# Attention stage of a three-part block: the value product a step later, jobs regrouped, normalisation in pieces, and three score banks with two for exp

### What does this kernel compute?

```
x = x + 0.5 * ffn(layernorm(x))          # x: 32 x 512 x 256, fp32
x = x + attn(layernorm(x))               # attn(x) itself returns x + out
x = x + 0.5 * ffn(layernorm(x))

def attn(x):                             # 16 heads of 16, window +-128, not causal
    q, k, v = split(x @ w_in.T + b_in)
    scores = (q @ k.T) / 4, outside the window -1e30
    ctx = softmax(scores) @ v
    return x + ctx @ w_out.T + b_out

def ffn(h):                              # shared SwiGLU + top-1 of 32 routed SwiGLU experts
    return shared(h) + grouped(h * sigmoid(max logit))
```

### What does the change do?

`sum_v` of a step is issued in the middle of the following step, between the first and the second pair of uses. In TensorE's order the jobs of place "a" come right behind it and those of place "b" at the end of the step; most jobs stand at "b" now. ScalarE does the "b" jobs of the step before and the "a" jobs of this one between its first two exponentials and the others, and copies the context bank after all of them. VectorE does the same between its maxima. psS has three banks and psT two, where it was two and three; `masked` has three buffers. VectorE's statistics and scaling of the batch two ahead are spread over steps 11, 12, 14 and 15.

```diff
@@ -1184,7 +1184,7 @@
         vare = sb("vare", [P, J])
         rstd = sb("rstd", [P, J])
         neg_half = sb("neg_half", [P, J])
-        masked = [sb(f"masked{v}", [P, 4 * P]) for v in range(2)]
+        masked = [sb(f"masked{v}", [P, 4 * P]) for v in range(3)]
         nmax = [sb(f"nmax{v}", [P, P]) for v in range(2)]
         mT_hi = [sb(f"mT_hi{v}", [QUAD * J, P], F32R) for v in range(2)]
         mT_lo = [sb(f"mT_lo{v}", [QUAD * J, P], F32R) for v in range(2)]
@@ -1275,8 +1275,9 @@
                 for n in (0, 2):
                     dve.tensor_scalar(bqk[:, n:n + 1], bqk_raw[:, n:n + 1], SCALE, None, ALU.mult)
 
-        psT = [ps(f"psT{v}", [P, 512]) for v in range(3)]
-        psS = [ps(f"psS{v}", [P, 512]) for v in range(2)]
+        S_BANKS, T_BANKS = 3, 2
+        psT = [ps(f"psT{v}", [P, 512]) for v in range(T_BANKS)]
+        psS = [ps(f"psS{v}", [P, 512]) for v in range(S_BANKS)]
         psC = ps("psC", [P, 512])
         psM = [ps(f"psM{v}", [P, 512]) for v in range(2)]
 
@@ -1329,12 +1330,12 @@
         dve_passed = sem("dve_passed")
 
 
-        SLOTS = [(0, "a", "m", 1, 0), (0, "b", "x", 0, 1), (1, "a", "c", 3, -1), (1, "b", "x", 1, 1),
-                 (2, "a", "p", 0, 1), (3, "a", "p", 1, 1),
-                 (4, "a", "m", 2, 0), (4, "b", "t", 0, -1), (5, "a", "c", 0, 0), (5, "b", "t", 1, -1),
-                 (6, "a", "o", 0, -1), (7, "a", "o", 1, -1),
-                 (8, "a", "m", 3, 0), (8, "b", "p", 2, 1), (9, "a", "c", 1, 0), (9, "b", "p", 3, 1),
-                 (10, "a", "v", 0, 1), (11, "a", "v", 1, 1), (12, "a", "m", 0, 1), (13, "a", "c", 2, 0)]
+        SLOTS = [(0, "a", "m", 1, 0), (0, "b", "x", 0, 1), (0, "b", "x", 1, 1), (1, "b", "c", 3, -1),
+                 (2, "b", "p", 0, 1), (3, "b", "p", 1, 1),
+                 (4, "a", "m", 2, 0), (4, "b", "t", 0, -1), (4, "b", "t", 1, -1), (5, "b", "c", 0, 0),
+                 (6, "b", "o", 0, -1), (7, "b", "o", 1, -1),
+                 (8, "a", "m", 3, 0), (8, "b", "p", 2, 1), (9, "b", "c", 1, 0), (10, "b", "p", 3, 1),
+                 (11, "b", "v", 0, 1), (12, "a", "m", 0, 1), (13, "b", "c", 2, 0), (14, "b", "v", 1, 1)]
         AHEAD = [("x", 0), ("x", 1), ("p", 0), ("p", 1), ("p", 2), ("p", 3), ("v", 0), ("v", 1)]
 
         def jobs(b):
@@ -1544,7 +1545,7 @@
                         act.wait_ge(t_ps, use(b, g, t, i) + 1)
                         if i == 0 and positive(step(b, g, t) - 3):
                             act.wait_ge(pv_ok, step(b, g, t) - 3)
-                        bank = psT[(USE_AT[t] + i) % 3]
+                        bank = psT[(USE_AT[t] + i) % T_BANKS]
                         if USES[t] == 2:
                             act.activation(probT[t][:, 2 * i:2 * i + 2, 0:2 * P], bank[:].rearrange("p (h q) -> p h q", h=2),
                                            ACT.Exp).then_inc(ex_ok, 1)
@@ -1565,16 +1566,14 @@
                             t_ = (t + 1) % J
                             uses = range(USES[t_]) if within(b_) else range(0)
                             exps(b_, g_, t_, uses[0:2])
+                            for one in jobs_of(b, J * g + t - 1, "b") + jobs_of(b, J * g + t, "a"):
+                                job(*one)
+                            exps(b_, g_, t_, uses[2:])
                             if t == 0:
                                 if g > 0:
                                     take_context(b, g - 1)
                                 elif positive(b):
                                     take_context(b - 1, QUADS - 1)
-                            for one in jobs_of(b, J * g + t, "a"):
-                                job(*one)
-                            exps(b_, g_, t_, uses[2:])
-                            for one in jobs_of(b, J * g + t, "b"):
-                                job(*one)
 
                 for at, (kind, n) in enumerate(AHEAD):
                     job(kind, n, 0, at % 2)
@@ -1587,11 +1586,14 @@
 
             @block.vector
             def _(dve):
-                def norm(b):
-                    dve.wait_ge(x_ok, J * b + J)
-                    for j in range(J):
+                def look(b, pieces):
+                    dve.wait_ge(x_ok, J * b + pieces[-1] + 1)
+                    for j in pieces:
                         last = dve.bn_stats(stats[:, j, :], x[:, j, :])
-                    last.then_inc(stat_ok, 1)
+                    return last
+
+                def norm(b, pieces):
+                    look(b, pieces).then_inc(stat_ok, 1)
                     dve.wait_ge(stat_ok, 2 * b + 1)
                     hold(dve, dve_passed)
                     for j in range(J):
@@ -1600,14 +1602,16 @@
                     dve.wait_ge(stat_ok, 2 * b + 2)
                     dve.tensor_scalar(vare[:], mv[:, :, 1], EPS, None, ALU.add).then_inc(vare_ok, 1)
 
-                def scale(b):
-                    dve.wait_ge(rstd_ok, b + 1)
-                    if positive(b):
-                        dve.wait_ge(x_ps, KD * b)
-                        dve.wait_ge(sum_ok, J * b)
-                    for j in range(J):
+                def scale(b, pieces):
+                    if pieces[0] == 0:
+                        dve.wait_ge(rstd_ok, b + 1)
+                        if positive(b):
+                            dve.wait_ge(x_ps, KD * b)
+                            dve.wait_ge(sum_ok, J * b)
+                    for j in pieces:
                         last = dve.tensor_scalar(xn[:, j, :], x[:, j, :], mv[:, j, 0:1], rstd[:, j:j + 1], ALU.subtract, ALU.mult)
-                    last.then_inc(xn_ok, 1)
+                    if pieces[-1] == J - 1:
+                        last.then_inc(xn_ok, 1)
 
                 def job(kind, n, b, bank, v):
 
@@ -1666,8 +1670,8 @@
                         at = 1 if t == 0 else 0
                         for n, head in enumerate(heads(t, i)):
                             last = dve.tensor_tensor_reduce(
-                                masked[(USE_AT[t] + i) % 2][:, n * 2 * P:n * 2 * P + w].rearrange("p (a c) -> p a c", c=P),
-                                psS[(USE_AT[t] + i) % 2][:, n * 2 * P:n * 2 * P + w].rearrange("p (a c) -> p a c", c=P),
+                                masked[(USE_AT[t] + i) % S_BANKS][:, n * 2 * P:n * 2 * P + w].rearrange("p (a c) -> p a c", c=P),
+                                psS[(USE_AT[t] + i) % S_BANKS][:, n * 2 * P:n * 2 * P + w].rearrange("p (a c) -> p a c", c=P),
                                 beyond[:, at:at + WIDE[t], :], 1.0, -3e38, ALU.add, ALU.max,
                                 nmax[g % 2][:, J * head + t:J * head + t + 1])
                         last.then_inc(mx_ok, 1)
@@ -1688,19 +1692,25 @@
                             uses = range(USES[t]) if within(b_) else range(0)
                             maxima(b_, g_, t, uses[0:2])
                             jobs_at(st - 1, "b")
+                            jobs_at(st, "a")
                             maxima(b_, g_, t, uses[2:])
-                            jobs_at(st, "a")
-                            if st == 12 and within(b + 2):
-                                norm(b + 2)
-                            if st == 14 and within(b + 2):
-                                scale(b + 2)
-
-                norm(0)
-                scale(0)
+                            if within(b + 2):
+                                if st == 11:
+                                    look(b + 2, (0, 1))
+                                elif st == 12:
+                                    norm(b + 2, (2, 3))
+                                elif st == 14:
+                                    scale(b + 2, (0, 1))
+                                elif st == 15:
+                                    scale(b + 2, (2, 3))
+
+                every = tuple(range(J))
+                norm(0, every)
+                scale(0, every)
                 for at, (kind, n) in enumerate(AHEAD):
                     job(kind, n, 0, at % 2, 0)
-                norm(1)
-                scale(1)
+                norm(1, every)
+                scale(1, every)
                 for g in range(2):
                     for t in range(J):
                         maxima(0, g, t, range(USES[t]))
@@ -1776,11 +1786,11 @@
                     if t == 0 and i == 0:
                         pe.wait_ge(q_in[g], 32 * b + 32)
                         pe.wait_ge(k_in[g], 16 * b + 16)
-                    if positive(use(b, g, t, i) - 1):
-                        pe.wait_ge(mx_ok, use(b, g, t, i) - 1)
+                    if positive(use(b, g, t, i) - S_BANKS + 1):
+                        pe.wait_ge(mx_ok, use(b, g, t, i) - S_BANKS + 1)
                     w = WIDE[t] * P
                     for n, head in enumerate(heads(t, i)):
-                        last = pe.matmul(psS[(USE_AT[t] + i) % 2][:, n * 2 * P:n * 2 * P + w], q_st[g][0:ROWS, head, t * P:(t + 1) * P],
```

(46 more changed lines are left out.)

### Where does the old version spend its time?

How to read it: one execution, slowest core, us unless ns; L and a number is a source line. 1 busy time by engine, 2 the same in 40 slices (tenths; PEclk the granted TensorE clock), 3 DMA queues, 4 the chain that set the end, 5 groups by cost and what they waited for, 6 DMA issues and landing times. The chain is left out here.

```text
span 5410.5 us, 103197 instructions
## 1 busy us (share of the span) xinstructions
PE 4722.8 (87%) x28122; PEld 3756.7 (69%) x28125; DVE 2863.8 (53%) x8494; ACT 1986.8 (37%) x4001; POOL 2341.4 (43%) x2285
## 2 busy tenths in 40 slices
PE   8599997999986988888888888988588799998787
PEld 8488886888874655555555555558477688887666
DVE  7744443333336767666666666758744233333444
ACT  1133332333333544444444444441122233333222
POOL 1123333555544444444444444431255545553653
PEclk9799998999997999999999999995699999999899
DMA  8644443333334444444444444426355434332454
GB/s 268 208 133 136 139 138 127 123 122 124 122 96 119 142 129 132 128 123 126 135 123 135 130 123 131 134 84 196 111 182 164 143 111 135 119 127 82 153 153 126
DMA packets 536612, 734.53 MB, mean 136 GB/s; under 512 B 44032, under 2 KB 395264, under 8 KB 536320
## 3 DMA queue, kind: packets, MB, share of 16 engines
q1 hardware_dynamic: 484096, 563.02, 34.1%
q0 software_dynamic: 52224, 167.82, 9.5%
HBM read 438.63 MB, written 289.93 MB: 135 GB/s over the span
## 5 line engine op out<-in xcount | busy, mean ns | idle before, releaser
L1668 DVE CUSTOM_DVE_ANT_0 at_masked<-at_psS,at_beyond 128x384 f32<-128x384 f32 (+1 forms) x2048 | 905.8, 488 | 559.1 <-PE at_psS L1783 553.3
L1783 PE MATMUL at_psS<-at_k_st,at_q_st 96*128 96x384 f32 (+1 forms) x2048 | 601.6, 342 | 72.2 <-DVE at_nmax L1668 50.5
L1552 ACT ACTIVATE at_probT<-at_psT 128x384 f32<-128x384 f32 x1024 | 457.3, 483 | 311.0 <-PE at_psT L1801 307.6
L1783 PEld LDWEIGHTS at_psS<-at_k_st,at_q_st 96*128 96x128 f32 x2048 | 395.8, 199 | 149.0 <-DVE at_nmax L1668 119.6
L1479 POOL TENSOR_SCALAR_AFFINE_SELECT at_probT<-at_probT 128x512 f32<-128x512 f32 x384 | 244.0, 636 | 564.2 <-ACT at_probT L1552 439.8
L1549 ACT ACTIVATE at_probT<-at_psT 128x512 f32<-128x512 f32 x512 | 278.1, 595 | 431.1 <-PE at_psT L1798 431.1
L1801 PE MATMUL at_psT<-at_q_st,at_k_st 98*128 98x384 f32 x1024 | 388.6, 401 | 45.9 <-issue 45.7
L1483 POOL TENSOR_SCALAR_AFFINE_SELECT at_probT<-at_probT 128x512 f32<-128x512 f32 x384 | 243.6, 634 | 425.3 <-ACT at_probT L1549 425.3
L1813 PE MATMUL at_psC<-at_probT,at_v_col 128*32 128x256 f32 (+1 forms) x4096 | 395.6, 459 | 19.4 <-ACT at_cu L1559 16.8
L1801 PEld LDWEIGHTS at_psT<-at_q_st,at_k_st 98*128 98x128 f32 x1024 | 195.6, 198 | 157.8 <-issue 113.0
L995 DVE TENSOR_TENSOR f2e_h<-f2e_act_g,f2e_psU 128x512 f32<-128x512 f32 x148 | 101.8, 688 | 248.6 <-PE f2e_psU L1043 248.6
(11 more groups left out here) (384 smaller groups left out, 14207.1 us busy)
## 6 DMA issues: line engine op xcount, KB each, us to landing
stack_d<-at_pr_hi SPq DMA_DIRECT2D x128, 512.0 KB, 2.8
at_k_st<-stack_d SPq DMA_DIRECT2D x128, 384.0 KB, 4.1
at_q_st<-stack_d SPq DMA_DIRECT2D x256, 192.0 KB, 4.6
stack_d<-at_pr_lo SPq DMA_DIRECT2D x128, 256.0 KB, 3.0
grouped_d<-zeros SPq DMA_DIRECT2D x20, 1024.0 KB, 7.5
f2e_x<-grouped_d SPq DMA_DIRECT2D x148, 128.0 KB, 2.1
routed_d<-f2e_o SPq DMA_DIRECT2D x148, 128.0 KB, 1.7
f1e_x<-grouped_d SPq DMA_DIRECT2D x144, 128.0 KB, 2.1
```

The source lines that it names most:

```text
L1552: act.activation(probT[t][:, i, :], bank[:, 0:3 * P], ACT.Exp).then_inc(ex_ok, 1)
L1668: last = dve.tensor_tensor_reduce(masked[(USE_AT[t] + i) % 2][:, n * 2 * P:n * 2 * P + w].rearrange("p (a c) -> p a c", c=P), psS[(USE_AT[ ...
L1783: last = pe.matmul(psS[(USE_AT[t] + i) % 2][:, n * 2 * P:n * 2 * P + w], q_st[g][0:ROWS, head, t * P:(t + 1) * P], k_st[g][0:ROWS, head // ...
```

### What were the times without the change?

| | |
|---|---|
| median of 3 runs | 5409.6 us (5406.98 to 5415.47) |
| the profiled execution | 5412.23 us |
| its span | 5410.5 us |
| mean granted TensorE clock | 0.934 |
| TensorE matmul busy (PE) | 4722.8 us, 87% |
| VectorE busy (DVE) | 2863.8 us, 53% |
| GpSimd busy (POOL) | 2341.4 us, 43% |
| ScalarE busy (ACT) | 1986.8 us, 37% |

### What was predicted before the run?

TensorE was taken to bound the attention stage, with 168 us of idle time to win. Gains of 100 + 34 + 17 = 151 us, less 30 given back, left 120 and gave 5290 us, between 5200 and 5405.

### What happened to the run time?

Change in run time: -3.2%.

The changed kernel took 5244.22 us (median; 5237.3 to 5247.06), the kernel before 5412.53 us in the same comparison: ratio 0.9684, 95% interval 0.9663 to 0.9704, so 168 us faster. The range of 5200 to 5405 held it; the forecast of 5290 was 46 us too high.

The account below looks back on a forecast made before the run.

Parts of the forecast that it names:

- TensorE sets the pace, and only its idle time can be won, 168 us of it: Attention stage: TensorE is the busiest engine, and its idle time by cause, together 168 us, is all that can be won.
- The waits for xT_lo and ctxT_lo, 100 us, go nearly whole by the new places: TensorE's waits in attention, 51.1 and 49.3 us: projections and output products now come a step or more later, winning 100.
- The third score bank brings 34 us and the lost exp bank takes 30: Attention: scores run one use further ahead of VectorE, two thirds of 50.5 us; transposed scores waiting for exponentials give back 30.
- The late value product brings 17 us, since masks and the copy of the context bank are ready: Attention: one step late, the value product finds masks made and leaves ScalarE a step to copy psC, winning 17 us.
- Two exp banks could cost 0.4 us at the start of every step: Strongest way to slower: TensorE waits 0.4 us in each of 512 steps, 205 us, ending near 5460 us; slower had chance 0.12.

### Why the prediction came out right, and which of its steps did not

The main cause of the measured 168 us is that the value product now stands in the middle of the step; the jobs' new places and the third score bank add to it. With the rest as changed and the product put back to the end of its own step the kernel took 5506 us, 262 us more than with the change. With the product kept a step late but moved to the end of the step it took 5461 us, still 216 us more (an estimated 12 of them because ScalarE copies the context bank later there). That separates position from lateness: some 200 us hang on the position. With the old job places and the rest as changed the kernel took 5320 us: 76 us more than with the change, and still 94 less than before. The parts lean on each other: with the new job places alone the kernel took 5612 us against 5415 before, with the product alone moved 5478.

How the position works is in the lengths of the trace. A step of the attention issues two or four transposed scores and, between them, two or four scores for a later quad. A pair of one each, both 384 columns wide, takes TensorE about 0.36 us, while ScalarE starts an exponential of that width every 0.39 us (one of 512 columns every 0.49) and VectorE a maximum every 0.48 us. So TensorE runs into the two engines in the second half of a step unless something stands in the middle. With the change the value product stands behind the first two pairs in every step, and the jobs fill the end. No run put other work of the same length there, so that it is the filling that helps is read from the waits.

Why the product suits the middle is in the rows of the weight loads. After each product the next full-width load sits idle for 0.4 or 0.6 us. Before, these pauses came at the step's end, in front of psT, mostly with no releaser, and added over 200 us to the waits for ScalarE and VectorE that came in the middle. Now many fall where the other engines have to be waited for anyway, and one pause serves both: behind a product 277 loads have ScalarE or VectorE as releaser after and 141 had before. The pauses themselves stayed (324 us before, 308 after), while all other waits of the attention's loads fell from 480 to 331 us. With the product late but at the step's end the pauses took 312 us and the other waits 519. The loads of psT that had idled 258 us without a releaser now idle so for 49 us, all of it in 12 long waits that both kernels have, with 81 us put down to ScalarE; some 110 us without a releaser came up in front of jobs. The Trainium skill, TensorEngine Tiling (Array Packing), Key Properties, states that a change of tiling mode drains TensorE; the product uses tiles 32 columns wide (128*32 in its rows) and all else full width, and the trace agrees, with 0.41 us idle behind products of 256 columns and 0.62 or 0.63 behind those of 384. No run here took the tiling away, so the drain as the reason of the pause is argued, while its place and size are shown.

The steps of the prediction:

- *TensorE sets the pace, and only its idle time can be won, 168 us of it.* Half right. TensorE sets the pace, but of 165 us of span only 78 were idle time in the rows of matmuls; 87 us came out of its busy time. The total of 168 is the measured gain by coincidence only.
- *The waits for xT_lo and ctxT_lo, 100 us, go nearly whole by the new places.* All their rows together fell from 110 to 15 us, but 61 us of waiting for psM banks came in their stead at other jobs (24.4 for the projection's low half, 24.2 for the output, 12.5 for the maxima's low half). All waits of jobs for VectorE went from 118 to 77 us: 41 us, not 100. And the step left out the price: by themselves the new places leave the middle of the step empty and cost 197 us.
- *The third score bank brings 34 us and the lost exp bank takes 30.* Mis-sized. With both put back the kernel took 5290 us, so the pair is worth 45 us, not 4. The wait for the maxima went from 50.5 to 12.4 us, and the wait for exponentials is 15.4 us instead of 30.
- *The late value product brings 17 us, since masks and the copy of the context bank are ready.* This is the step that failed. The 17 us did go; but the product's place in the step, which the prediction didn't price, is what some 200 us hang on.
- *The clock was not in the sum.* The trace gives TensorE 717 us at 1.2 GHz in the whole execution before and 620 after; most of the difference lies in the middle of the stage (184 and 96). At 1.2 GHz the output product's matmuls followed each other every 0.21 us, at 2.4 GHz every 0.12, so 97 us less at the low level is worth about 42 to 48 us. The rule of the Trainium skill, TensorE: Matmul & The Clock Gate, Terms, is that throttled time costs (1 - K/N) of itself, where K of N clock pulses pass; at half rate it makes it 48 us, an estimate in line with those rows.
- *Two exp banks could cost 0.4 us at the start of every step.* They did not; with three banks back the kernel was slower. The 0.41 us that this price was read from is the pause behind a product of 256 columns, which is as long where nothing released the load.

So the total was near, 46 us off, because a gain put too high (the waits for low halves) stood against three put too low or left out (the product's position, the banks, the clock); that is luck. The parts put back one at a time (76, 262 and 45 us) add up to 383 us, far over 168, so they can't be read as shares.

Left open is what the rest of the change does, as none of it was undone by itself: the normalisation in pieces, ScalarE's jobs in the next step's middle instead of at the step's end, VectorE's jobs ahead of its last maxima, and the copy of the context bank behind all exponentials. It may matter much. The kernel with only the product moved took 5478 us, the changed kernel with the old job places 5320; between the two lie just these, the banks, and the product ahead of a job of the same step instead of behind it. The clock is a part of it: the first has 188 us more at 1.2 GHz (836 against 647), an estimated 81 to 94 of the 158 us. The loss of 63 us with the product alone moved is likewise mostly the clock, as no idle time was lost there (688.0 us against 687.7) and 119 us more were spent at 1.2 GHz, an estimated 51 to 60.

### What carries over to other kernels?

Where one engine feeds two slower ones in bursts, look at what stands between the halves of a burst, and price a piece of work by where it stands as well as by the wait that it ends. Moving work away from a wait may empty the very place where it hid another; the moves have to be judged together, as here one alone cost 197 us, another alone 63, and the whole change brought 168. Idle weight loads without a releaser are worth reading: a pause that can't be avoided is cheapest where another engine is waited for.

### What did the runs show of the hardware?

- Full-width weight loads behind a group of 32-column matmuls sat idle for 0.41 us (256 columns) and 0.62 or 0.63 us (384 columns), at 2.4 GHz, in the median of every kernel that was run. At 1.2 GHz the 13 pauses behind 256 columns in the kernel before took 0.81 us, and those behind 384 up to 1.24 us; in the changed kernel 11 of 16 behind 256 columns took only 0.44.
- The granted clock did not go by TensorE's busy share alone. In the middle of the stage it was 0.95 before (87% busy) and 0.97 after (91%), but 0.96 with the late product at the step's end and 0.92 with the product alone moved, both 88% busy. The last one had 31 waits each for xT_lo and ctxT_lo of up to 2.0 and 1.8 us, the one before it none longer than 0.7; but the kernel before had such waits too (up to 1.9 and 1.7 us) at 0.95. So they alone don't settle the clock, and what does stays open.
- Of the 87 us of busy time that TensorE lost, some 40 are not explained by the clock. The number of matmuls is the same and their ends are modelled, so it is likely stalled time that the rows count as busy, but no row shows it. The median matmul into psT of 384 columns went from 421 to 342 ns, yet it was 343 ns with the new job places alone too, the slowest kernel of all.
